# Graph attention and a mixture of experts on one core: first packs by two queues and by head groups, the experts' groups cut 6 + 2 instead of 5 + 3, shorter spacing of results, weights in twelve pieces

### What is the reference?

```
x: (8, 1024, 128), adj: (8, 1024, 1024) int32; 8 heads of 16; 16 experts, hidden 256, top 2
xn  = layernorm(x)
q, k, v = xn @ Wq, xn @ Wk, xn @ Wv             # split into heads
w   = softmax(where(adj > 0, q k^T / 4, -1e9))
x   = x + (w v) @ Wo + bo
xn2 = layernorm(x)
p   = softmax(xn2 @ gate_w + gate_b); the two largest, divided by their sum
out = x + sum over the two experts e: p_e * ((silu(xn2 @ w1[e]) * (xn2 @ w2[e])) @ w3[e])
```

### What does the change do?

The first group of graphs grows from five to six, with its routing one half later (all in half 13) and 24 instead of 20 sends of two tiles, of which most follow the half's own GpSimd work; the late sends shrink from 24 to 16 tiles, and the tiles of the two groups become 112 and 48. The results of the first group are loaded every two tiles instead of every three. Expert weights come in twelve pieces between the loads for the sends. In the first graph, chunks 1 and 3 are split on GpSimd, the packs are loaded four heads at a time with the q pack issued by SyncE and the k pack by ScalarE, ScalarE's fill of the selector rows follows that, and the second graph's chunks move into the first pass. Omitted from the diff: buffers of the route moved (count and offset share one), positions of steps moved within a half ("norm" from 42 to 48, "logit" from 47 to 53, and such), renamed calls.

```diff
-SPLIT = 5
+SPLIT = 6
...
-ROUTE_A = 2 * SPLIT + 2
-
-SENDS = ((), range(0, 4)), (range(4, 8), range(8, 12)), (range(12, 16), range(16, 20))
+ROUTE_A = 2 * SPLIT + 1
+
+SENDS = (range(0, 0), range(0, 9)), (range(9, 10), range(10, 19)), (range(19, 20), range(20, 24))
...
     if unit == -1:
-        for graph in range(2):
-            for a in range(2):
-                yield "xT", 2 * graph + a
-            for a in range(CHUNKS if graph == 0 else 2):
-                yield "chunk", CHUNKS * graph + a
-            if graph == 0:
-                for a in range(2):
-                    yield "V", a
-    if unit == 7:
-        yield "chunk", CHUNKS + 2
-    if unit == 15:
-        yield "chunk", CHUNKS + 3
+        for a in range(2):
+            yield "xT", a
+        for a in range(CHUNKS):
+            yield "chunk", a
+        for a in range(2):
+            yield "V", a
+    if unit in (1, 3):
+        yield "xT", 2 + (unit == 3)
+    if unit in (5, 7, 11, 15):
+        yield "chunk", CHUNKS + (5, 7, 11, 15).index(unit)
...
+        def load_first(eng, w):
+
+            eng.wait_ge(parts_stored[w], 16 * (CHUNKS // 2))
+            pack, blocks = (qpack, kpack)[w], (Q_BLOCKS, K_BLOCKS)[w]
+            for g, arrived in enumerate((packs_begun, packs_loaded)):
+                own = slice(g * HPG, (g + 1) * HPG)
+                for i in range(len(blocks)):
+
+                    j = i ^ w
+                    eng.dma_start(pack[j * HD:(j + 1) * HD, 0, own, :],
+                                  t.parts_dram[0, w, blocks[j]].rearrange("(h d) n -> d h n", d=HD)[:, own, :])\
+                        .then_inc(arrived, 16)
...
-            def load_experts(first, count, half):
+            def load_expert(w, first, half):
 
                 sp.wait_ge(ring_done, order.through("score", half, U2 - 1))
-                for w, src in enumerate((w1, w2)):
-                    sp.dma_start(w12[:, first:first + count, w * HID:(w + 1) * HID],
-                                 src[first:first + count].rearrange("e d h -> d e h")).then_inc(weights_loaded, 16)
-
-            def load_last_weights():
-                for k in range(KH):
-                    sp.dma_start(w3_sb[:, :, k, :], w3.rearrange("e (k p) d -> k p e d", p=P)[k]).then_inc(weights_loaded, 16)
+                if w < 2:
+                    sp.dma_start(w12[:, first:first + 4, w * HID:(w + 1) * HID],
+                                 (w1, w2)[w][first:first + 4].rearrange("e d h -> d e h")).then_inc(weights_loaded, 16)
+                else:
+                    sp.dma_start(w3_sb[:, first:first + 4, :, :],
+                                 w3[first:first + 4].rearrange("e (k p) d -> p e k d", p=P)).then_inc(weights_loaded, 16)
+
+            weights = [(w, first, HALVES - 3) for first in (8, 12, 0) for w in range(2)]
+            weights += [(2, first, HALVES - 3) for first in range(0, E, 4)]
+            weights += [(w, 4, HALVES - 2) for w in range(2)]
...
-            load_packs(0)
+            load_first(sp, 0)
...
+                sends = [s for part in SENDS[n - HALVES + 3] for s in part] if n >= HALVES - 3 else []
+                early = len(SENDS[n - HALVES + 3][0]) + STAGED - 1 if n >= HALVES - 3 else 0
+                for s in sends[:early]:
+                    load_staged(s)
+                    if n >= HALVES - 2 and weights:
+                        load_expert(*weights.pop(0))
...
-                at = n - (slots[0] + XRING + 18)
-                if at >= 0 and at % 3 == 0 and at // 3 < OWN:
-                    load_results(at // 3)
-                if at >= 7 and (at - 7) % 3 == 0 and (at - 7) // 3 < OWN:
+                at = n - (slots[0] + XRING + 12)
+                if at >= 0 and at % 2 == 0 and at // 2 < OWN:
+                    load_results(at // 2)
+                if at >= 9 and at % 2 == 1 and (at - 9) // 2 < OWN:
                     store_out(stored)
                     stored += 1
...
             make_mask(0, 0)
             make_mask(0, 1)
+            for c in range(1, CHUNKS, 2):
+                split(pool, c)
...
+                if n >= HALVES - 3:
+                    for s in SENDS[n - HALVES + 3][0]:
+                        send(s)
...
+                if n == 0 and i == 0:
+                    pe.wait_ge(packs_begun, 16 * LOADS)
+                if n % 2 == 0 and i == (HPG if n == 0 else 0):
                     pe.wait_ge(packs_loaded, 16 * LOADS * (n // 2 + 1))
...
-            act.wait_ge(sel_step, 4)
-            for b2 in range(2):
-                nc.scalar.activation(kpack[SROWS:AROWS, b2, :, :], sel[SROWS:AROWS, :].unsqueeze(2).broadcast_to([MROWS, H, N]),
-                                     ACT.Copy).then_inc(sel_placed, 1)
             for i in range(-1, U1):
                 for stage, a in ring_before(i):
                     beside(stage, a)
+                if i == -1:
+                    load_first(act, 1)
+                    act.wait_ge(sel_step, 4)
+                    for b2 in range(2):
+                        nc.scalar.activation(kpack[SROWS:AROWS, b2, :, :],
+                                             sel[SROWS:AROWS, :].unsqueeze(2).broadcast_to([MROWS, H, N]),
+                                             ACT.Copy).then_inc(sel_placed, 1)
...
-            for c in range(CHUNKS):
+            for c in range(0, CHUNKS, 2):
...
+                        choose = 2 if n == ROUTE_A else 18
+                        if u == choose:
...
-                    if n in (ROUTE_A, ROUTE_A + 1) and u % 4 == 2 and (n > ROUTE_A or u in (18, 22, 26) or u >= 50):
-                        next(routing, None)
+                        if u in (9, 11, 13) or u % 2 == 1 and u >= 25 and (u < 45 or u % 4 == 1):
...
-                at = i - (slots[0] + 22)
-                if at >= 0 and at % 3 == 0 and at // 3 < OWN:
-                    add_results(at // 3)
+                at = i - (slots[0] + 16)
+                if at >= 0 and at % 2 == 0 and at // 2 < OWN:
+                    add_results(at // 2)
```

More of the change, by code:

```diff
@@ L72, in ring_after @@
             yield "proj", c
-        if u == 42:
+        if u == 48:
             yield "norm", c
-        if u == 47:
+        if u == 53:
             yield "logit", c
@@ L87, in ring_after @@
     if n == ROUTE_A:
[L88 to L91, removed]
+        if u in (17, 19):
+            yield "count", (u == 19)
+        if u in (21, 23):
+            yield "rank", (u == 23)
 def ring_before(unit):
     if unit == -1:
-        for graph in range(2):
-            for a in range(2):
-                yield "xT", 2 * graph + a
-            for a in range(CHUNKS if graph == 0 else 2):
-                yield "chunk", CHUNKS * graph + a
-            if graph == 0:
-                for a in range(2):
-                    yield "V", a
-    if unit == 7:
-        yield "chunk", CHUNKS + 2
-    if unit == 15:
-        yield "chunk", CHUNKS + 3
+        for a in range(2):
[8 more added lines that the diff above has]
+        yield "chunk", CHUNKS + (5, 7, 11, 15).index(unit)
     if unit in (19, 23):
@@ L233, in __init__ @@
         self.upto_flat = cut(1, m)
[L234 to L238, removed]
+        self.offset, self.offset_flat = self.count, self.count_flat
+        self.rank = cut(2, m).rearrange("p (t e) -> p t e", e=E)
+        self.scan_ones = cut(3, m)
+        self.chosen = [area[:, 4 * m + j * m // 2:4 * m + (j + 1) * m // 2].bitcast(BF16).rearrange("p (t e) -> p t e", e=E)
                        for j in range(2)]
-        self.either_flat = area[:, 6 * m:6 * m + m // 2].bitcast(BF16)
+        self.either_flat = area[:, 5 * m:5 * m + m // 2].bitcast(BF16)
         self.either = self.either_flat.rearrange("p (t e) -> p t e", e=E)
@@ L347, in layer @@
         adj_loaded = [sem(f"adj_loaded{r}") for r in range(ADJ_RING)]
-        packs_loaded, mask_done = sem("packs_loaded"), sem("mask_done")
+        packs_begun, packs_loaded, mask_done = sem("packs_begun"), sem("packs_loaded"), sem("mask_done")
         s1_done, s1_free, neg_step = sem("s1_done"), sem("s1_free"), sem("neg_step")
@@ L547, in _ @@
                     load_packs(n // 2 + 1)
[L548 to L553, removed]
                 for tile in range(4 * n + 10, 4 * n + 14):
                     load_adj(tile)
-                if HALVES - 2 <= n < HALVES:
-                    for s in SENDS[n - HALVES + 3][0]:
-                        load_staged(s)
+                sends = [s for part in SENDS[n - HALVES + 3] for s in part] if n >= HALVES - 3 else []
[4 more added lines that the diff above has]
+                        load_expert(*weights.pop(0))
                 chunk = CHUNKS * ((n + 3) // 2)
@@ L566, in _ @@
                         store_parts(c)
-                if HALVES - 3 <= n < HALVES:
-                    for s in SENDS[n - HALVES + 3][1]:
-                        load_staged(s)
+                for s in sends[early:]:
+                    load_staged(s)
+                    if n >= HALVES - 2 and weights:
```

(35 more changed lines are left out.)

### What did one profiled run look like?

How to read it: one execution, slowest core, us unless ns; L and a number is a source line. 1 busy time by engine, 2 the same in 40 slices (tenths; PEclk the granted TensorE clock), 3 DMA queues, 4 the chain that set the end, 5 groups by cost and what they waited for, 6 DMA issues and landing times.

```text
span 1539.8 us, 30020 instructions
## 1 busy us (share of the span) xinstructions
PE 1391.0 (90%) x10472; PEld 763.2 (50%) x10472; DVE 932.1 (61%) x2260; ACT 843.5 (55%) x1712; POOL 779.9 (51%) x694
## 2 busy tenths in 40 slices
PE   3369999999999999999999999999798899989873
PEld 2024555455555545554555555445454566656552
DVE  5287857776676667667665867796520355434443
ACT  5005666566566656665665666566465465545331
POOL 5341571375337236543733553344677467777742
PEclk8569999999999999999999999999999899999997
DMA  4889117112711621180153118005242433323544
GB/s 137 147 289 231 56 66 96 59 57 67 118 36 56 92 74 56 49 136 35 50 90 83 42 63 118 28 28 191 81 117 68 128 97 83 92 79 87 171 142 134
DMA packets 132835, 147.49 MB, mean 96 GB/s; under 512 B 13202, under 2 KB 99873, under 8 KB 132688
## 3 DMA queue, kind: packets, MB, share of 16 engines
q1 hardware_dynamic: 123472, 128.63, 35.4%
q0 software_dynamic: 9216, 16.94, 3.3%
HBM read 96.98 MB, written 50.63 MB: 96 GB/s over the span
## 4 chain that ended last, share of the span: by engine, by line
PE 68%; DMA 10%; POOL 8%; issue 6%; DVE 4%; SPq 3%; ACT 2%; POOLq 0%; DVEq 0%; ACTq 0%
PE st_ps L778 13%; PE pv_ps L796 13%; PE st_ps L782 12%; PE s_ps L809 12%; PE s_ps L970 6%; DMA adj_in<-in_adj_dram 5%; PE st_ps L987 3%; DMA ytok_dram<-room 3%; POOL xs_dram L666 2%; POOL room L624 2%; DVE dump L1151 2%; PE st_ps L874 2%; PE s_ps L978 1%; DMA room<-ytok_dram 1%; POOL ytok_dram L728 1%
## 5 line engine op out<-in xcount | busy, mean ns | idle before, releaser
L1151 DVE CUSTOM_DVE_ANT_0 dump<-s_ps,room 128x1024 bf16<-128x1024 f32 x512 | 621.6, 1223 | 302.2 <-PE s_ps L809 223.8
L1024 ACT ACTIVATE hold<-st_ps 128x512 f32<-128x512 f32 x1024 | 579.2, 597 | 357.7 <-PE st_ps L782 357.7
L624 POOL TENSOR_SCALAR room<-adj_in 128x1024 bf16<-128x1024 int32 x64 | 232.3, 3630 | 450.7 <-issue 245.1
L782 PEld LDWEIGHTS st_ps<-identb,room 128*128 128x128 bf16 x4096 | 319.2, 98 | 176.9 <-issue 14.4
L782 PE MATMUL st_ps<-identb,room 128*128 128x128 bf16 x4096 | 400.4, 220 | 0.0
L778 PE MATMUL st_ps<-room 120*128 120x512 bf16 x1024 | 396.1, 387 | 2.5 <-issue 2.5
L809 PE MATMUL s_ps<-room 96*128 96x512 bf16 x1024 | 319.3, 395 | 55.8 <-DVE rowmax L1151 31.4
L796 PE MATMUL pv_ps<-hold 128*32 128x512 f32 x2048 | 276.1, 606 | 0.0
L778 PEld LDWEIGHTS st_ps<-room 120*128 120x128 bf16 x1024 | 99.5, 97 | 265.8 <-ACT hold L1024 189.0
L728 POOL DMA_INDIRECT ytok_dram<-room x160 | 157.2, 982 | 90.9 <-issue 40.1
L970 PE MATMUL s_ps<-room 128*128 x320 | 178.5, 640 | 3.9 <-DVE room L1391 1.6
(11 more groups left out here) (142 smaller groups left out, 1150.7 us busy)
## 6 DMA issues: line engine op xcount, KB each, us to landing
adj_in<-in_adj_dram SPq DMA_DIRECT2D x64, 512.0 KB, 3.6
room<-parts_dram SPq DMA_DIRECT2D x96, 256.0 KB, 14.8
parts_dram<-area SPq DMA_DIRECT2D x32, 384.0 KB, 2.6
hold<-xs_dram SPq DMA_DIRECT2D x160, 65.0 KB, 1.8
room<-ytok_dram SPq DMA_DIRECT2D x32, 256.0 KB, 3.3
xs_dram<-wide SPq DMA_DIRECT2D x1, 6240.0 KB, 19.2
adj_in<-xn_dram SPq DMA_DIRECT2D x40, 128.0 KB
xs_dram<-wide SPq DMA_DIRECT2D x1, 4160.0 KB, 30.2
```

Of the source, the lines that this page charges most:

```text
L624: nc.gpsimd.tensor_scalar(mask[:, mask_slot(n), q, :], adj_in[:, tile % ADJ_RING, :], 0.0, MASKED, ALU.is_le, ALU.mult).then_inc(mask_done, 1)
L782: last = nc.tensor.matmul(out[:, qt * P:(qt + 1) * P], mask[:, mask_slot(n), qt, kt * P:(kt + 1) * P], t.identb[:, :], start=False, stop=( ...
L1024: nc.scalar.activation(probs[:, u % P_RING, :], src, ACT.Exp, scale=SCALE).then_inc(drained, 1)
L1151: nc.vector.tensor_tensor_reduce(out=dump[:, k % 2, :], in0=s1_ps[:, k % S1_SLOTS, :], in1=mask[:, mask_slot(n), qt, :], scale=1.0, scalar ...
```

### How fast was the old version?

| what | value |
|---|---|
| time, median of 3 runs | 1537.15 us (1530.29 to 1538.3) |
| profiled execution, its own time | 1541.53 us |
| its span in the trace | 1539.8 us |
| mean granted TensorE clock | 0.952 of full speed |
| busy: PE / VectorE / ScalarE / GpSimd | 1391.0 / 932.1 / 843.5 / 779.9 us |
| PE busy from 0 to 120 us | 57.4 us |
| PE busy from 200 to 1000 us | 785.0 of 800 us |
| PE busy from 1100 to 1200 us | 79.0 of 100 us |
| PE busy from 1400 to 1540 us | 98.5 of 140 us |

### What did the forecast say?

TensorE is busy throughout between 200 and 1000 us, so only the two ends can move. An earlier expert stage, its faster tiles and a shorter end sum to 10 + 20 + 4 = 34 us; 32 kept, for 1505 us, between 1477 and 1530.

### Did it help?

Change in run time: -1.1%.

| | before | after |
|---|---|---|
| median | 1533.72 us (4 runs, 1528.4 to 1538.3) | 1516.03 us (4 runs, 1515.07 to 1517.56) |
| ratio of the times | | 0.9887, 95% interval 0.9847 to 0.9927 |
| profiled execution, its own time | 1541.53 us | 1515.54 us |
| its span | 1539.8 us | 1513.8 us |
| main pass begins (first main-pass matmul) | 111.9 us | 98.7 us |

The change is faster by 17.7 us. The spans differ by 26 us, because the profiled execution of before is some 8 us above its median; differences between the traces are therefore read by stage and not added up to the median. The stages say it plainly: in these traces the expert stage begins 27 us earlier and then takes as long as before, although it has sixteen late scatters fewer.

What follows compares the result with a forecast made beforehand.

Steps and rivals of the forecast that it cites:

- The start: Before the main pass: 13.9 us of selector rows hidden behind the load, VectorE splitting halved, four tiles on half packs; about 12 us.
- The expert stage starts 10 us earlier: First group's last scatter: sixteen more scatters cost 20 us, about paid for by reordered sends and weights in pieces; about 10 us.
- 20 us from the backlog of scatters: Expert stage: 32 late scatters instead of 48 let GpSimd catch up before results are due; about 20 us.
- 24 for both: Expert stage and its end: 20 us from fewer late scatters, 4 us from fewer halves of results.
- Four instead of six halves of results at the end: Very end of the kernel: fewer halves of results left to handle, saving another 4 us.
- The way to the other side: Half 13 routing delays sends, 20 us of scatters precede the expert stage, row loads crowded; about 1546 us, slower at 0.06.
- The late gain: Expert stage: about 20 us from ten tiles in each of two slow stretches, and something around them.

### Why was the prediction right, and where it was wrong?

The change made the kernel 17.7 us faster (1533.72 to 1516.03 us), against a forecast of 32; the time lies inside the stated range, 1477 to 1530 us. That it does is in part luck: two errors of the forecast offset each other. The main cause of the outcome has two parts. The expert stage begins 23 to 27 us earlier (1200.1 us in the trace before, 1196.8 in another run that shares its program up to there, 1173.4 after). But from there to the end nothing is gained (339.7 us before, 340.4 after). The smaller late group is worth 13.7 us there, and a stall takes it back. In the stall VectorE waits, at each addition of a half's results, for their load, and loading results every two tiles instead of every three made it dearer: it cost 18.3 us before (taken away there alone, the kernel took 1515.9 us) and 33.1 us after (taken away there alone, 1482.9 us).

- *The start, 12 us by hiding the selector rows, splitting on two engines and beginning on half a pack.* Right. The main pass begins 13.2 us earlier in the trace, and with the start alone put into the kernel before the time fell by 9.2 us (ratio 0.9931). Its parts were not tried one by one. The packs took 26.8 us from the first issue to the last wait before (36.7 to 63.5 us) and 28.6 after (29.8 to 58.4), so they did not come faster by two queues; they were issued 7 us sooner, and four tiles ran at 49 us on half the heads. The Trainium skill states, in "DMA: Bandwidth & Descriptors", section "Issuing engines are not separate DMA queues", that transfers started by several engines run on the same 16 DMA engines and that only issue time is saved. The traces are in line with it, with 26.8 against 28.6 us, but they differ in more than the queues.

- *The expert stage starts 10 us earlier, since the weights in pieces about pay for sixteen more scatters.* Right in direction, but mis-sized: 27 us in the trace. With the start alone put into the kernel before, the first group's last scatter began at 1181.0 us instead of 1195.9 (1192.6 in another run of the same program up to there), so the start brought 12 to 15 us of it. The other 12 (1181.0 to 1169.1 us) came of the sends: they begin 7 us earlier still, and 96 scatters take 146 us where 80 took 151. GpSimd's waits for staged rows, 29.4 us before, were known from the trace and were not put into the sum; 0.6 us of them are left. In the trace before, 15.9 us of them stood behind six weight loads, of which the first waited 9.8 us for scores, and 10.9 behind stores of normalised rows. How much the weights in pieces, the rows loaded ahead of those stores and the nine sends in half 13 brought each is open. With ten of the twelve pieces issued ahead of the staged loads the kernel took 1537.9 us, 21.9 us more, but mainly for another reason: the eleventh piece stood between two staged loads in SyncE's program, and SyncE waited 26.2 us there for TensorE's scores. For the load behind the ten pieces GpSimd waited 5.2 us.

- *In the expert stage, 20 us from the backlog of scatters: behind by 28 tiles, results loaded late, additions holding up the tiles.* This step failed. The backlog was there and filled the ring of 28 buffers for results, but that cost one hole of about four tiles at 1350 to 1375 us, some 7 us; the slow stretch from 1425 to 1475 us (10 tiles in 25 us) did not come from it. With the additions moved four tiles later and the backlog left as it was, the same stretch ran at 14 and 15 tiles. The cause was the distance in the programs: the load is released by the scaling of one tile, and the addition follows one tile later, so a wait comes back with every result, whoever is late (25.0 us over ten results before). The change kept that distance, raised the results in the loop from ten to twelve and left two tiles instead of three to hide a round trip in: by the times 2.8 us a result (33.1 over twelve) instead of 1.8 (18.3 over ten). The spacing and the number were not tried apart; at 1.8 us each, two more results would account for 4 of the 15 us.

- *What the smaller late group is worth* shows only with that stall away in both kernels: from the first transposed tile to the end 319.7 us with five graphs (1196.8 to 1516.5) and 306.0 with six (1174.8 to 1480.8), so 13.7 us. About 7 lie in the stage, where the hole is gone (VectorE has no wait for result scatters from 1300 to 1400 us after), and 7 behind its last transposed tile (32.0 to 25.3 us). The forecast had 24 for both.

- *Four instead of six halves of results at the end, 4 us.* About right with the change as it is: from the last transposed tile to the end 28.3 us before and 25.1 after.

- *The way to the other side: routing six graphs in half 13 delays the sends, results every two tiles crowd the row loads, and the late gain is lost.* The sends were not delayed (first scatter at 1023.1 us instead of 1045.0). The late gain was lost, but the transfers were not crowded. With the additions six tiles later 224 to 250 GB/s went through at full tile pace, where the stalled kernel moved 135 to 149. In the Trainium skill, "DMA: Bandwidth & Descriptors", section "Rules for kernel authors", the advice for overlapping is to issue the DMA early, compute, and wait on its semaphore late. This case puts a number on the waiting side: six tiles later are worth 33.1 us.

So a gain larger than forecast ahead of the expert stage and a missing one from its start to the end partly offset each other, and the range held for a reason that the prediction did not give.

### What carries over to other kernels?

When an engine waits for a load, look up in the programs which instruction of that same engine released the load, and count the work between the two: if it is shorter than the round trip, the wait returns in every round, and a closer spacing makes it dearer. A backlog seen on one engine is a suspect, not a cause, until the tiles of the stretch are compared with the backlog left in place. A program that issues loads is a line too: what waits in it holds back every load behind it. Before moving bulk loads, look up what each of them waits for and which small load comes next; here 26.2 us of waiting for scores, between two small loads, held a small load back for 18.0 us, and ten bulk loads ahead of another held that one back for 5.2.

### What did the runs show of the hardware that was not expected?

Ten weight pieces (512 KB each) issued in one run on SyncE's queue, just ahead of a staged load of 128 KB, left GpSimd waiting 5.2 us for that load; one wait for scores in the same program, ahead of the next staged load, left it waiting 18.0 us. With the pieces issued one by one behind the staged loads, GpSimd waited 0.6 us for staged rows in all. Twelve 256 KB packs took about as long by one queue (26.8 us) as their 24 halves by two (28.6 us), both with adjacency loads alongside.
